# Cross-attention and block-diagonal FFN on one core: attention after all four query tiles, scores right behind it, in the steps without a value product

## The edit

In the steps with c = 1 and c = 2 (16 of the 32) TensorE's order was K, Q0, Q1, Q2, attend, Q3, Y0, scores, Y1, Y2, Y3; it becomes K, Q0, Q1, Q2, Q3, attend, scores, Y0, Y1, Y2, Y3. ScalarE and VectorE take the parts of Q3 ahead of those of the attention output in these steps. The scores of these steps go to banks 3, 2, 1, 0 in place of 3, 4, 1, 5. The steps with c = 0 and c = 3 keep their order. The waits in `project_out` on the scores of the next step remain.

```diff
-        B_K, B_Q, B_V, B_S = 1, [2, 0, 3, 1], [2, 0], [(3, 4), (1, 5)]
+        B_K, B_Q, B_V = 1, [2, 0, 3, 1], [2, 0]
...
+        S_BEHIND_V, S_BEHIND_O = [(3, 4), (1, 5)], [(3, 2), (1, 0)]
+        B_S = [S_BEHIND_V, S_BEHIND_O, S_BEHIND_O, S_BEHIND_V]
...
                 q_hi_part(S + 1, 2)
-                o_hi_parts(S)
-                q_hi_part(S + 1, 3)
+                if c == 1 or c == 2:
+                    q_hi_part(S + 1, 3)
+                    o_hi_parts(S)
+                else:
+                    o_hi_parts(S)
+                    q_hi_part(S + 1, 3)
...
                 q_lo_part(S + 1, 2)
-                o_lo_parts(S, G)
-                q_lo_part(S + 1, 3)
+                if c == 1 or c == 2:
+                    q_lo_part(S + 1, 3)
+                    o_lo_parts(S, G)
+                else:
+                    o_lo_parts(S, G)
+                    q_lo_part(S + 1, 3)
...
                 proj_q(m, 2)
+                if c == 1 or c == 2:
+                    pe.wait_ge(k_ready, S * 2 + 4)
+                    proj_q(m, 3)
                 for r in range(2):
                     pe.wait_ge(pT_ready, S * 2 + (r + 1))
                     pe.wait_ge(y_left, S * NT + (2 * r + 2))
                     attend(r, SLOT[c])
-                pe.wait_ge(k_ready, S * 2 + 4)
-                proj_q(m, 3)
-                first = 0
                 if c == 0 or c == 3:
+                    pe.wait_ge(k_ready, S * 2 + 4)
+                    proj_q(m, 3)
                     pe.wait_ge(q_ready, S * GQ + (GQ + 2))
                     if c == 3:
                         pe.wait_ge(wv_ready, pair + 2)
                     proj_v(m)
-                else:
-                    if n == 0:
-                        pe.wait_ge(wo_ready, G + 1)
-                    project_out(S, True, (0,))
-                    first = 1
+                    pe.wait_ge(o_ready, S * 4 + 4)
+                first = 0
                 pe.wait_ge(q_ready, S * GQ + 2 * GQ)
-                pe.wait_ge(o_ready, S * 4 + 4)
-                scores(0)
-                scores(1)
+                scores(0, B_S[c])
+                scores(1, B_S[c])
```

More of the change, by code:

```diff
@@ L525, in swap_sum, with low_scores_out @@
                 swap(far_sum, row_sum).then_inc(sum_swapped, 1)
-            def low_scores_out(S, i, keys_staged=None):
+            def low_scores_out(S, i, banks, keys_staged=None):
                 act.wait_ge(s_mm, S * 2 + (i + 1))
@@ L534, in low_scores_out @@
                 for e in range(2):
-                    copy(scoresT[keys(e), i, :], bank(B_S[i][e])[keys(1 - e), :]).then_inc(low_out, 1)
+                    copy(scoresT[keys(e), i, :], bank(banks[i][e])[keys(1 - e), :]).then_inc(low_out, 1)
             def exps(S, i):
@@ L586, in step @@
                     v_hi_part(pair * 2 + 1, 1, 0)
-                low_scores_out(S + 1, 0, G + 2 if next_kv else None)
+                low_scores_out(S + 1, 0, B_S[c], G + 2 if next_kv else None)
                 if c == 3:
@@ L591, in step @@
                     v_hi_part(pair * 2 + 1, 1, 1)
-                low_scores_out(S + 1, 1)
+                low_scores_out(S + 1, 1, B_S[c])
                 if late_root_of is not None:
@@ L644, in _ @@
             xT_hi_parts(1)
-            low_scores_out(0, 0, 1)
-            low_scores_out(0, 1)
+            low_scores_out(0, 0, S_BEHIND_V, 1)
+            low_scores_out(0, 1, S_BEHIND_V)
             v_hi_part(0, 0, 0)
@@ L744, in spread, with add_scores @@
                 return half_blocks(rows, i).unsqueeze(2).broadcast_to([P, 16, 32])
-            def add_scores(S, i):
+            def add_scores(S, i, banks):
                 for e in range(2):
                     dve.wait_ge(low_out, S * 4 + i * 2 + (e + 1))
-                    nc.vector.tensor_tensor(scoresT[keys(e), i, :], bank(B_S[i][e])[keys(e), :], scoresT[keys(e), i, :],
+                    nc.vector.tensor_tensor(scoresT[keys(e), i, :], bank(banks[i][e])[keys(e), :], scoresT[keys(e), i, :],
                                             ALU.add).then_inc(scores_out, 1)
@@ L835, in step @@
                     v_lo_part(pair * 2 + 1, 1, 0)
-                add_scores(S + 1, 0)
+                add_scores(S + 1, 0, B_S[c])
                 if c == 2 and refill != 2 * HALVES:
@@ L843, in step @@
                     v_lo_part(pair * 2 + 1, 1, 1)
-                add_scores(S + 1, 1)
+                add_scores(S + 1, 1, B_S[c])
                 turn_scores(S + 1, 1)
@@ L926, in _ @@
             xT_lo_parts(1)
-            add_scores(0, 0)
-            add_scores(0, 1)
+            add_scores(0, 0, S_BEHIND_V)
+            add_scores(0, 1, S_BEHIND_V)
             dve.wait_ge(wv_ready, 1)
@@ L1025, in proj_v, with scores @@
                         mm.then_inc(v_mm, 1)
-            def scores(i):
+            def scores(i, banks):
                 for b in range(4 * i, 4 * i + 4):
-                    o = bank(B_S[i][b % 2])[:, (b // 2 % 2) * 256:(b // 2 % 2) * 256 + 256]
+                    o = bank(banks[i][b % 2])[:, (b // 2 % 2) * 256:(b // 2 % 2) * 256 + 256]
                     for part, q in enumerate((q_hi, q_lo)):
@@ L1172, in _ @@
             pe.wait_ge(q_ready, GQ)
-            scores(0)
-            scores(1)
+            scores(0, S_BEHIND_V)
+            scores(1, S_BEHIND_V)
             pe.wait_ge(wv_ready, 1)
```

## The computation

```python
def xattn(query, kv, Wq, bq, Wkv, bkv, Wo, bo):       # query = layernorm(x), kv = ctx
    q = (query @ Wq + bq).reshape(B, L, 8, 4, 128)     # B = 32, L = 64
    k_, v_ = jnp.split(kv @ Wkv + bkv, 2, axis=-1)
    k = k_.reshape(B, Lk, 8, 128)                      # Lk = 64
    v = v_.reshape(B, Lk, 8, 128)
    scores = jnp.einsum('blkgd,bmkd->bkglm', q, k) / sqrt(128)
    attn = jax.nn.softmax(scores, axis=-1)
    o = jnp.einsum('bkglm,bmkd->blkgd', attn, v).reshape(B, L, 4096)
    return o @ Wo + bo
x = x + xattn(layernorm(x), ctx, ...)
x = x + jnp.einsum('bsh,oh->bso', layernorm(x), W * mask)
```

## The kernel as it stood

| | before |
|---|---|
| median of 3 runs | 1072.22 us (1071.08 to 1072.24) |
| the profiled execution, its own time | 1070.27 us |
| its span in the profile | 1068.4 us |
| TensorE matmul busy | 1063.1 us (100%) |
| TensorE weight load busy | 904.1 us (85%) |
| VectorE busy | 784.7 us (73%) |
| ScalarE busy | 535.0 us (50%) |
| GpSimd busy | 242.1 us (23%) |
| granted TensorE clock, all 40 slices | 9 tenths or more |
| chain that ended last, by engine | TensorE 97%, VectorE 2% |

### Its profile

One profiled execution on the slowest core, in us unless ns is written; L12 is line 12 of the kernel. 1 busy time (PEld: TensorE's weight loads), 2 busy tenths in 40 slices (PEclk: granted clock), 3 DMA queues, 4 the chain that ended last, 5 costly groups with the idle time before them and its releaser, 6 DMA issues.

```text
span 1068.4 us, 15857 instructions
## 1 busy us (share of the span) xinstructions
PE 1063.1 (100%) x5876; PEld 904.1 (85%) x5876; DVE 784.7 (73%) x1354; ACT 535.0 (50%) x1036; POOL 242.1 (23%) x197
## 2 busy tenths in 40 slices
PE   9999999999999999999999999999999999999999
PEld 7888888888888888888888888888888888888887
DVE  7877766677666777877967777577776676787994
ACT  5744545355444645556654553536354364555520
POOL 3440504022030502215152130404012050401100
PEclk9999999999999999999999999999999999999999
DMA  6530202011020211022541120202102030110222
GB/s 227 178 118 13 98 1 73 16 44 64 10 79 0 69 39 57 13 76 73 178 168 40 30 79 1 88 0 69 39 13 76 0 108 0 51 50 1 79 99 99
DMA packets 45831, 67.17 MB, mean 63 GB/s; under 512 B 4064, under 2 KB 18144, under 8 KB 45792
## 3 DMA queue, kind: packets, MB, share of 16 engines
q1 hardware_dynamic: 45792, 66.64, 18.6%
HBM read 60.34 MB, written 6.29 MB: 62 GB/s over the span
## 4 chain that ended last, share of the span: by engine, by line
PE 97%; DVE 2%; DMA 0%; POOL 0%; issue 0%; ACT 0%; SPq 0%; ACTq 0%
PE ps L961 86%; PE ps L1033 6%; PE ps L1044 5%; PE ps L972 1%; DMA x_stage<-x 0%; DVE scoresT L749 0%; POOL cT_lo L384 0%; DVE xT_lo L672 0%; DVE x_stage L715 0%; DVE probs L756 0%; DVE stats L689 0%; DVE row_max L758 0%; DVE cT_lo L911 0%; PE ps L1001 0%; PE ps L1004 0%
## 5 line engine op out<-in xcount | busy, mean ns | idle before, releaser
L341 POOL TENSOR_TENSOR wo_lo<-wo_stage,wo_hi 128x512 fp32r<-128x512 f32 x64 | 80.8, 1295 | 606.6 <-ACT wo_hi L437 606.6
L961 PE MATMUL ps<-xT_hi,wq_hi 128*128 128x512 f32 x508 | 201.2, 396 | 0.0
L961 PE MATMUL ps<-wo_hi,o_hi 128*128 128x512 f32 x512 | 200.3, 391 | 0.0
L961 PE MATMUL ps<-wo_lo,o_hi 128*128 128x512 f32 x512 | 199.6, 390 | 0.0
L961 PE MATMUL ps<-wo_hi,o_lo 128*128 128x512 f32 x512 | 199.3, 389 | 0.0
L961 PE MATMUL ps<-xT_lo,wq_hi 128*128 128x512 f32 x508 | 198.0, 390 | 0.0
L961 PE MATMUL ps<-xT_hi,wq_lo 128*128 128x512 f32 x508 | 197.6, 389 | 0.0
L673 DVE SCALAR_TENSOR_TENSOR q_lo<-ps,bias_now,q_hi 128x512 fp32r<-128x512 f32 x128 | 92.8, 746 | 89.4 <-ACT q_hi L437 89.4
L749 DVE TENSOR_TENSOR scoresT<-ps,scoresT 64x512 f32<-64x512 f32 x128 | 88.0, 688 | 88.4 <-ACT scoresT L437 85.9
L437 ACT ACTIVATE q_hi<-ps,bias_now 128x512 fp32r<-128x512 f32 x128 | 84.9, 690 | 89.8 <-PE ps L961 87.1
L961 PEld LDWEIGHTS ps<-xT_hi,wq_hi 128*128 128x128 f32 x508 | 95.3, 188 | 23.1
(11 more groups left out here) (111 smaller groups left out, 2013.5 us busy)
## 6 DMA issues: line engine op xcount, KB each, us to landing
wo_stage<-wo SPq DMA_DIRECT2D x16, 1024.0 KB, 5.3
wq_stage<-wq SPq DMA_DIRECT2D x15, 1024.0 KB, 5.5
scoresT<-wkv SPq DMA_DIRECT2D x16, 256.0 KB, 2.7
probs<-wkv SPq DMA_DIRECT2D x8, 512.0 KB, 3.3
acc<-x SPq DMA_DIRECT2D x4, 1024.0 KB, 6.1
x_stage<-x SPq DMA_DIRECT2D x3, 1024.0 KB, 7.0
wo_stage<-ctxT SPq DMA_DIRECT2D x8, 256.0 KB, 5.3
ctx_stage<-ctxT SPq DMA_DIRECT2D x8, 256.0 KB, 3.9
```

Source lines behind the costliest of these rows:

```text
L341: return nc.gpsimd.tensor_tensor(lo, stage, f32(hi), ALU.subtract)
L961: mm = nc.tensor.matmul(o, a, b, start=(3 * n + i == 0), stop=(3 * n + i == last))
```

## A guess before measuring

The prediction took TensorE to bound the kernel. It summed 1072.2 us + 2.9 (short cover) - 0.5 (saved slow starts), rounded up a little for the wait, to 1075.0 us, with a range of 1071.9 to 1078.5.

## Timing with the edit

The kernel now needs 0.7% more time.

The changed kernel takes 1079.11 us (median of 6 runs, 1077.51 to 1080.75); the kernel before took 1071.42 us beside it (6 runs, 1071.08 to 1072.24). The ratio is 1.007, with a 95% interval of 1.0061 to 1.008: 7.7 us, 0.7% slower. The forecast was 1075.0 us in a range of 1071.9 to 1078.5: the right direction, but a time outside the range.

What follows compares the result with a forecast made beforehand.

Steps and rivals of the forecast that it cites:

- TensorE bounds the kernel: Whole kernel: TensorE is busy for 1063.1 of 1068.4 us, so the changed steps hold hardly any waits to remove.
- Attend too short a cover between Q3 and the scores: Changed steps: the first weight load behind attend waits for Q3's remainder, until 1.70 us after Q3, not 1.52; 2.9 us lost.
- A slow start of wide matmuls saved: Changed steps: one slow start of wide matmuls goes away, some 0.03 us a step, 0.5 us gained in sum.
- The rest stays covered: Output tiles and softmax chain: scores give time to split the attention output, the chain starts earlier, consumers no earlier; no cost.
- The way to the other side: Some steps: softmax results or freed banks held TensorE up unseen, and longer distance removes that; about 1069.5 us, faster 0.07.

## Afterwards

### Why the prediction was wrong

The forecast was 2.8 us slower (1075.0 against the 1072.2 it started from), from a wait in all 16 changed steps; the kernel became 7.7 us slower, and none of it came from that wait. So the right direction was luck.

**TensorE bounds the kernel, and no wait is left for a new order to remove: right.** It is busy for 99 to 100% of the span before and after, and no step became shorter by more than 0.02 us. So the change could hardly win anything.

**Attend too short a cover between Q3 and the scores, 0.18 us in each of 16 steps, 2.9 us: wrong, though not what cost the time.** The time of Q3's remainder was forecast exactly (1.67 us after Q3, measured 1.67). What failed is the assumption that, without a wait, the first weights behind attend would load 0.19 us ahead of their matmul, 1.52 us after the end of the product ahead of attend. Attend uses the array in two halves of 64 rows, and on leaving it the next full-array weights start to load only with the next matmul, 1.71 us after that end in the kernel before. With the wait they load 1.73 us after it. So the cost is 0.02 us, and the c = 1 steps show it: 28.25 us after, 28.26 before. With the new order kept in the c = 1 steps alone the kernel took 1071.02 us beside 1071.51 of the kernel before. (The Trainium skill, TensorEngine Tiling (Array Packing), Key Properties, says that changing the tiling mode drains TensorE; the trace agrees: 0.21 us from the last matmul of attend to the next one, where two of attend are 0.12 apart.)

**A slow start of wide matmuls saved, 0.03 us a step: it hardly counts.** The c = 1 steps, which show it together with the small wait, came out 0.01 us shorter.

**"The rest stays covered", no cost for the output tiles and the softmax chain: this is the step that failed.** It said that the softmax chain starts earlier and its consumers come no earlier; its rows were all of a c = 1 step, and it took them to hold for all 16. In step 14, a c = 2 step, the sums that open the chain start 0.8 us later and their first consumers come 2.7 us earlier. Two things in the c = 2 steps were left out.

- In a c = 2 step other than 30 ScalarE has four weight copies (3.5 us) to do between Q3 and taking the scores out of PSUM. Before, they ran beside an output product of 2.7 us and the scores. With the attention output's copies (2.4 us) now between Q3 and these, and the scores 2.8 us earlier, the scores lie in PSUM.
- Two of these steps (14 and 30) also transpose the next tokens into banks that the scores must have left. The old order had two output tiles ahead of the first transposes, the new one has one. In both TensorE wants them 2.7 us earlier. In step 14 ScalarE takes the scores 0.8 us later; in step 30 VectorE sums them 1.1 us later, because the remainders of the attention output (2.73 us) now come ahead of its masking of the linear layer's weights (2.35 us), which comes ahead of the sums.

**The main cause of the 7.7 us is this:** in steps 14 and 30 TensorE waits 2.35 and 2.31 us for the scores to be summed out of PSUM, and behind the first of these waits its granted clock fell to half for over 3 us, another 1.7 us. These two steps are 4.2 and 2.0 us longer. Of the remaining loss 1.3 us is 0.22 us in each of six other c = 2 steps, where the last output tile still waits for scores with which it no longer shares a bank. Together that is 7.5 us in the profiled executions, where the medians differ by 7.7.

Three runs show it. Moving only ScalarE's query-weight copies behind the scores brought the time from 1079.11 to 1073.67 us. Moving only the transposes one output tile later brought it to 1073.85 us, with the wait and the fall of the clock in step 14 both gone. Dropping the needless waits as well brought it to 1072.03 us, not to be told from the kernel before. In step 30 moving ScalarE's copies took 0.7 us from the wait of 2.31 us; that VectorE's order makes the rest is read from the trace and was not tried by itself.

**The way to the other side, hidden waits that the longer distance removes, about 1069.5 us: did not occur.** No step became shorter by more than 0.02 us.

### What to carry to other kernels

When work is moved earlier on the engine that bounds a kernel, look at the in-order queue of every engine that has to take its result, and in every kind of step: a step with extra work (new weights, new tokens) has another slack than the one that was read. Count how much of the bounding engine's work stands between a product and the first one that needs its bank back; here one tile of 2.7 us was the difference between no wait and 2.3 us. And when banks change, the waits that guarded the old sharing should be gone through again.

### What the runs showed of the hardware that was not expected

- An idle stretch of 2.35 us of TensorE was followed by more than 3 us at half the clock (0.50 to 0.55 granted), which cost 1.7 us, on top of the wait. One of 2.49 us at the start of the same execution was also followed by half the clock, from 11.4 to 14.6 us; one of 2.31 us later in it was not, nor was one of 0.94 us in the kernel with ScalarE's query-weight copies behind the scores. Over the six runs of the changed kernel the mean granted clock was 0.997 or 0.998 five times and 1.0 once, and that one was the fastest (1077.51 us); where in the other runs the clock fell, their means don't show, and 2 of 31 runs of the kernel before have 0.998 too. The Trainium skill (TensorE: Matmul & The Clock Gate, Part 1) describes a gate that halves the clock by how busy the array lately was, and calls its moment variable from run to run. These runs agree: of the stretches of 2.35 and 2.31 us only one was followed by a fall, and the mean clock differs from run to run.
- On leaving the 64-row form the next full-array weight load starts together with its matmul in the trace (both at 206.69 us), where within Q2 a load starts 0.22 us ahead of its matmul (204.53 and 204.75 us). So a wait worked out at 0.18 us at that place cost 0.02 us.
